# Moving the small tiles to the front of SBUF with a pad, and keeping the zeros of the idle products in the output tile

**Profile.** One profiled execution on the slowest core, in us unless ns is written; L12 is line 12 of the kernel. 1 busy time (PEld: TensorE's weight loads), 2 busy tenths in 40 slices (PEclk: granted clock), 3 DMA queues, 4 the chain that ended last, 5 costly groups with the idle time before them and its releaser, 6 DMA issues.

```text
span 433.0 us, 8037 instructions
## 1 busy us (share of the span) xinstructions
PE 422.3 (98%) x3054; PEld 395.0 (91%) x3054; DVE 282.7 (65%) x369; ACT 230.1 (53%) x302; POOL 4.9 (1%) x9
## 2 busy tenths in 40 slices
PE   6899999999999999999999999999999999999995
PEld 4899999999999999999999999999999999999995
DVE  6898684876667476576567847477656656665552
ACT  5686574555556445464545645346554544555431
POOL 3100000000000000000000000000000000000000
PEclk9999999999999999999999999999999999999999
DMA  4774442283444344124545323424334444332001
GB/s 156 309 254 164 180 182 88 97 324 117 156 137 152 127 145 147 66 81 148 195 145 173 103 99 110 145 81 145 136 100 149 167 146 147 95 124 74 2 0 50
DMA packets 14077, 58.62 MB, mean 135 GB/s; under 512 B 1377, under 2 KB 3681, under 8 KB 14049
## 3 DMA queue, kind: packets, MB, share of 16 engines
q1 hardware_dynamic: 14048, 58.24, 38.7%
HBM read 56.14 MB, written 2.10 MB: 134 GB/s over the span
## 4 chain that ended last, share of the span: by engine, by line
PE 96%; DVE 1%; DMA 1%; ACT 0%; issue 0%; SPq 0%
PE out_ps L528 10%; PE out_ps L527 10%; PE gate_ps L526 10%; PE out_ps L526 10%; PE gate_ps L527 10%; PE gate_ps L528 10%; PE up_ps L527 10%; PE up_ps L526 10%; PE up_ps L528 10%; PE l_ps L526 1%; PE l_ps L527 1%; PE l_ps L528 1%; DMA x_in<-x 1%; DVE x L420 0%; DVE prob L366 0%
## 5 line engine op out<-in xcount | busy, mean ns | idle before, releaser
L387 DVE TENSOR_TENSOR w_lo<-w_raw,w_hi 128x1536 fp32r<-128x1536 f32 x64 | 112.2, 1753 | 4.8 <-ACT w_hi L289 4.7
L296 ACT ACTIVATE gelu<-gate_ps 128x512 f32<-128x512 f32 x96 | 57.2, 596 | 102.0 <-PE gate_ps L528 102.0
L289 ACT ACTIVATE w_hi<-w_raw 128x1536 fp32r<-128x1536 f32 x64 | 94.7, 1480 | 0.1
L459 DVE SCALAR_TENSOR_TENSOR hid<-gelu,route_w,up_ps 128x512 f32<-128x512 f32 x64 | 47.8, 746 | 71.3 <-PE up_ps L528 45.3
L308 ACT ACTIVATE hid_hi<-hid 128x512 fp32r<-128x512 f32 x96 | 60.6, 631 | 61.4 <-DVE hid L456 43.2
L387 DVE TENSOR_TENSOR hid_lo<-hid,hid_hi 128x512 fp32r<-128x512 f32 x96 | 66.0, 687 | 19.0 <-ACT hid_hi L308 19.0
L528 PE MATMUL out_ps<-hid_hi,w_hi 128*128 128x256 f32 x256 | 72.2, 282 | 0.0
L527 PE MATMUL out_ps<-hid_lo,w_hi 128*128 128x256 f32 x256 | 72.0, 281 | 0.0
L526 PE MATMUL out_ps<-hid_hi,w_lo 128*128 128x256 f32 x256 | 72.0, 281 | 0.0
L526 PE MATMUL gate_ps<-x_hi,w_lo 128*128 128x256 f32 (+1 forms) x256 | 71.4, 279 | 0.1
L527 PE MATMUL gate_ps<-x_lo,w_hi 128*128 128x256 f32 (+1 forms) x256 | 71.1, 278 | 0.0
(11 more groups left out here) (78 smaller groups left out, 616.4 us busy)
## 6 DMA issues: line engine op xcount, KB each, us to landing
w_raw<-experts SPq DMA_DIRECT2D x64, 768.0 KB, 4.4
s_raw<-shared SPq DMA_DIRECT2D x8, 384.0 KB, 3.2
x_in<-x SPq DMA_DIRECT2D x4, 512.0 KB, 4.8
outT<-y SPq DMA_DIRECT2D x8, 256.0 KB, 2.9
small_in<-small SPq DMA_DIRECT2D x1, 293.0 KB, 2.8
base<-base_wT SPq DMA_DIRECT2D x1, 256.0 KB, 4.3
```

Of the source, the lines that this page charges most:

```text
L289: nc.scalar.activation(w_hi[:, r % SPLIT, :], w_raw[:, r % RAW, :], ACT.Copy).then_inc(w_hi_done, 1)
L296: nc.scalar.activation(gelu[:, s % 2, :], gate_ps[s % 2][:], ACT.Gelu_apprx_tanh) \
L387: return nc.vector.tensor_tensor(out, value, hi.bitcast(F32), ALU.subtract)
L459: ins = nc.vector.scalar_tensor_tensor(hid[:, s % 2, :], gelu[:, s % 2, :], w, up_ps[s % 2][:], ALU.mult, ALU.mult)
```

**Old kernel.**

- time, median of 3 runs: 435.33 us (435.17 to 435.81)
- the profiled execution, span: 433.0 us
- TensorE matmul busy: 422.3 us (98%), 3054 instructions
- TensorE weight load busy: 395.0 us (91%)
- VectorE busy: 282.7 us (65%)
- ScalarE busy: 230.1 us (53%)
- TensorE's idle time ahead of groups: layer 0, first gate, idle products: 3.0, 1.7 and 1.1 us
- DMA, mean rate: 135 GB/s
- chain that ended last: TensorE 96%, VectorE 1%, DMA 1%

**Task.**

```python
# layer 0: w = cond_8
out = einsum('btc,oc->bto', x, W_base) + b_base
lora = einsum('bter,eor,be->bto', einsum('btc,erc->bter', x, As), Bs, w)
x = x + out + lora * 2.0
# layer 1: dense_w holds the two largest softmax shares of cond_8 for each item, normalised
def mlp(x, g, u, d): return einsum('bsi,ih->bsh', gelu(x @ g) * (x @ u), d)
x = x + sum_e(dense_w[:, e] * mlp(x, gate[e], up[e], down[e])) + mlp(x, shared_gate, shared_up, shared_down)
```

**Modification.** The small tiles (inputs of the routing and the routing's own) are allocated first. Behind them comes a tile of 54 floats for each partition that nothing uses. Then come the tiles that TensorE reads and the large ones, whose sizes are all multiples of 1024 bytes for each partition, so that each of the tiles that TensorE reads starts at a multiple of 1024 bytes. The tile `idle` (512 bytes) goes: the idle products read their bf16 zeros from the first 512 bytes of `y`, which VectorE first writes at the end of the first pair. No instruction is added, taken away or reordered on any engine; the memset of the zeros writes 128 fp32 elements and no longer 256 bf16 ones.

```diff
--- before.py
+++ after.py
@@ -54,6 +54,7 @@
     AHEAD = 2
     TOP = 8
     WARM = 18
+    SPARE = 54
     X_STEP, LORA_STEP, W_STEP, L0_STEP, X1_STEP = 3, 6, 8, 11, 13
 
     def step_of(r):
@@ -77,11 +78,20 @@
             return ctx.enter_context(nc.semaphore(name))
 
 
-        x_in = sb("x_in", [P, ITEMS * IC])
-        x_hi, x_lo = sb("x_hi", [P, ITEMS * IC], F32R), sb("x_lo", [P, ITEMS * IC], F32R)
         small_in = sb("small_in", [P, B_AT + H])
         bias, mix = small_in[:, BIAS_AT:MIX_AT], sb("mix", [P, B])
         a_raw, b_raw = small_in[:, A_AT:B_AT], small_in[:, B_AT:B_AT + H]
+        table = sb("table", [P, 4])
+        logits = small_in[:, LOGITS_AT:A_AT].rearrange("p (b e) -> p b e", e=E)
+        shifted, prob = sb("shifted", [P, B, E]), sb("prob", [P, B, E])
+        top_logit, total, both = (sb(n, [P, B, 1]) for n in ("top_logit", "total", "both"))
+        top = sb("top", [P, B, TOP])
+        top_e = sb("top_e", [P, B, TOP], U32)
+        share, share_mix, route_w = (sb(n, [P, B, 2]) for n in ("share", "share_mix", "route_w"))
+        sb("to_the_next_kilobyte", [P, SPARE])
+
+        x_in = sb("x_in", [P, ITEMS * IC])
+        x_hi, x_lo = sb("x_hi", [P, ITEMS * IC], F32R), sb("x_lo", [P, ITEMS * IC], F32R)
         a_hi, a_lo = sb("a_hi", [P, H], F32R), sb("a_lo", [P, H], F32R)
         mixed_b_hi, mixed_b_lo = sb("mixed_b_hi", [P, 2 * H], F32R), sb("mixed_b_lo", [P, 2 * H], F32R)
         base = sb("base", [P, KH * H])
@@ -90,15 +100,6 @@
         w0_hi, w0_lo = sb("w0_hi", [P, 2, KH * H], F32R), sb("w0_lo", [P, 2, KH * H], F32R)
         x1 = sb("x1", [P, 2 * ITEMS * IC])
         x1_hi, x1_lo = sb("x1_hi", [P, 2 * ITEMS * IC], F32R), sb("x1_lo", [P, 2 * ITEMS * IC], F32R)
-        table = sb("table", [P, 4])
-
-        logits = small_in[:, LOGITS_AT:A_AT].rearrange("p (b e) -> p b e", e=E)
-        shifted, prob = sb("shifted", [P, B, E]), sb("prob", [P, B, E])
-        top_logit, total, both = (sb(n, [P, B, 1]) for n in ("top_logit", "total", "both"))
-        top = sb("top", [P, B, TOP])
-        top_e = sb("top_e", [P, B, TOP], U32)
-        share, share_mix, route_w = (sb(n, [P, B, 2]) for n in ("share", "share_mix", "route_w"))
-        idle = sb("idle", [P, T], BF16)
 
         s_raw = sb("s_raw", [P, CW])
         s_hi, s_lo = sb("s_hi", [P, CHUNKS, CW], F32R), sb("s_lo", [P, CHUNKS, CW], F32R)
@@ -108,6 +109,7 @@
         hid = sb("hid", [P, 2, PT])
         hid_hi, hid_lo = sb("hid_hi", [P, HB, PT], F32R), sb("hid_lo", [P, HB, PT], F32R)
         y = sb("y", [P, KH, PT])
+        idle = y[:, 0, 0:T // 2].bitcast(BF16)
 
         def bank(name):
             return ctx.enter_context(nc.psum_tensor(name, [P, PT], F32))
@@ -237,7 +239,7 @@
         @block.gpsimd
         def _(pool):
             nc.gpsimd.memset(table[:], 0.0).then_inc(table_set, 1)
-            nc.gpsimd.memset(idle[:], 0.0).then_inc(idle_set, 1)
+            nc.gpsimd.memset(y[:, 0, 0:T // 2], 0.0).then_inc(idle_set, 1)
             for i in range(ITEMS):
                 pool.wait_ge(x_hi_done, i + 1)
                 c = slice(i * IC, (i + 1) * IC)
@@ -647,7 +649,7 @@
 
             pe.wait_ge(idle_set, 1)
             for _ in range(WARM):
-                nc.tensor.matmul(out_ps[0][:, 0:T], idle[:, 0:P], idle[:], start=True, stop=True)
+                nc.tensor.matmul(out_ps[0][:, 0:T], idle[:, 0:P], idle, start=True, stop=True)
             pe.wait_ge(a_hi_done, 1)
             pe.wait_ge(a_lo_done, 1)
             lora(0)
```

**Effect.** Run time went up by 2.7%.

The changed kernel takes 447.23 us (445.73 to 448.78, 4 runs) against 435.25 us of the kernel before in the same comparison: ratio 1.0266, 95% interval 1.0232 to 1.0300. It is 12 us slower.

What follows compares the result with a forecast made beforehand. TensorE, busy 422.3 of 433.0 us, was taken to set the time, with its 3054 instructions unchanged and only their pace open. The terms summed to 0 us, so likeliest 435.2 us, range 418 to 437 us.

Steps and rivals of the forecast that it cites:

- the excess belongs to the switch of weights and stays: sum 0 us: TensorE's products: time above the full-clock 106.7 ns per 256 columns comes from switching weights, not start addresses; change 0 us.
- aligned reads give 15 us back: Some 2304 routed-weight products of 256 columns: unaligned reads cost 6.6 ns each; 15 us back, 420 us, nearly as likely.
- other engines' traffic isn't the cause: Down products: they keep to 120 ns while VectorE sat idle for 1.33 us, so other engines' traffic doesn't slow them.
- The strongest way to a slower kernel: 1536 gate and up products: equal offsets meet in one SBUF part, 113.3 to 119 ns, 9 us, 444 us; slower 0.13.

**Why the prediction was wrong.**

**No change was forecast, 435.2 us, and the kernel takes 447.23 us.** The main cause is that the change gave all tiles that TensorE reads one and the same offset modulo 1024. Weights and moving operands of a product then start at equal addresses modulo 512 (half of the weight slices lie 512 bytes into their tile, and their pace is the same), and a float32r product of 256 columns takes 120.0 ns from start to start instead of 113.3 (gate and up of the experts). That is 7.6 us over the kernel, net of what the 512-column products gained; the other 4.2 us were lost at one jump of TensorE's loop. With all tiles that follow x1, the weights and hid tiles among them, moved 832 bytes on (so that x1, the input of gate and up, was again 192 bytes from the weights, modulo 1024), and everything else of the change kept, the kernel took 435.96 us and the products 113.3 ns again.

**The step that failed** is "the excess belongs to the switch of weights and stays: sum 0 us". It was read off layer 0, whose moving operand was held to be at a multiple of 1024 and which was no faster than the rest. Two things were wrong with that. The allocation doesn't start at zero: `x_hi` starts at 128 modulo 1024, as the pad needed for the multiples of 1024 shows (the small tiles and the pad take 896 modulo 1024, each tile rounded up to 32 bytes). And a pace that doesn't improve when one operand is aligned says nothing on the two operands together. Layer 0's operands were 352 bytes apart and its 24 products took 2.82 us; with equal offsets they took 2.87, so they too had a little to lose. The trace before had the better comparison: the gate and up products and the down products of the same expert read the same weight tiles with the same number of columns, and differ by 113.3 against 118 to 120 ns; their moving tiles were 192 bytes and 0 bytes from the weights. With the hid tiles of the kernel before moved 192 bytes on, and nothing else changed, its down products too took 113.3 ns and the kernel 432.02 us.

**That aligned reads give 15 us back**, to 420 us, was held nearly as likely as no change. Alignment by itself gave nothing: with the pad left out, so that all offsets were 800 and no longer 0, the changed kernel took 448.25 us with the same 120.0 ns.

**That other engines' traffic isn't the cause** was right: at the end of the kernel before, from 426.33 to 427.65 us, the down products kept to 120 ns, with VectorE idle up to 427.62, ScalarE since 425.6 and no DMA packet moving. The Trainium skill, "SBUF — State Buffer", section "Who interferes with whom", says that TensorE has two read ports of SBUF, one for the moving operand and one for weight loads, independent of each other. For the other engines the traces agree. For the two ports among themselves they don't: moving the weights and the tiles behind them against x1, with no other change, took the time from about 447 to 436 us.

**The strongest way to a slower kernel**, that weights and moving operands at equal offsets meet in the same part of SBUF, had the right condition, with a chance of 0.13 for slower; that they meet in one part of SBUF is not shown, only that the pace hangs on their distance. It was sized at 9 us, 1536 products at 5.7 ns. Measured are 8.5 us in these products, 0.7 in the experts' down products and 0.7 in the shared down products, LoRA and layer 0; the products of 512 columns in the shared gate and up gave 2.3 us back (233.3 to 226.7 ns), which the sum didn't have. Together that is the 7.6 us.

**The other 4.2 us were in no sum.** At the head of the third pair, where TensorE's loop jumps back, the changed kernel waits 2.3 us for nothing that the profile shows, and then runs eight products at 0.42 to 0.43 us each, the 1.2 GHz level, before the clock is back. With TensorE's loop written out the changed kernel took 443.09 us and the kernel before 435.53: the jump cost the one 4.1 us and the other nothing, and the 7.6 us between them are the pace. The DMA view of the stretch from 222 to 318 us shows in the changed kernel what it doesn't in the kernel before, where the instruction queue moved nothing:

```profile
q8 instruction: 8, 0.13, 0.5%
```

So in the kernel before the second pass of the loop ran on the instructions of the first, and in the changed one some were fetched again. The view doesn't say for which engine; that they were TensorE's is argued from the wait that went with its loop. The Trainium skill, "Runtime: NRT & Kernel Launch", section "Instruction fetch mechanics", says that instructions come in blocks of 16 KiB and that a taken branch whose target isn't in the current window of two pages has to fetch it first. The sizes agree (0.31 MB in 19 packets before, 0.44 MB in 27 after), and so does the changed kernel. The kernel before does not: it took the same jump without a fetch, though a pass is longer than two pages (with TensorE's loop written out in the changed kernel, 6 packets, 0.10 MB, moved in that stretch, three times the two pages). Why the target was no longer held in the changed kernel is open. The wait came in the two profiled executions with TensorE's loop whose gate and up products of 256 columns are 120.0 ns apart (the changed kernel, with and without its pad), and in none where they are 118.3 ns apart or less; the instructions are the same in all of them. That a slower pace brings it was not tried by itself.

**What to carry to other kernels.**

Where TensorE is the bound and switches weights with each product, look at the start-to-start time of each kind of product, not at the recorded length: a difference between two kinds with equal columns and the same weights, as here between up and down products, can be a matter of the operands' addresses, and an unused tile between them tests it. Padding every tile to the same round number is not a neutral tidying; try a few hundred bytes between the weights and the moving tiles, and price short and long products by themselves, since they moved in opposite directions here. When such a trial moves the time by more than the pace accounts for, look at the first row behind each jump back before the rest is put down to the pace.

**What the runs showed of the hardware.**

- The time from start to start of float32r products, by the distance of the start addresses modulo 512 (gate and up): equal offsets 120.0 ns (256 columns) and 226.7 ns (512), at 0 as at 800; weights 32 bytes above the moving operand 118.3 and 233.3; moving operand 192 bytes above the weights 113.3 and 233.3. At 2.4 GHz 256 and 512 columns are 106.7 and 213.3 ns, so 6.6 to 20 ns come on top. The distance is not all of it: 12 LoRA products with both operands at 480 took 1.41 us in the kernel before, 117.5 ns each, and 1.44 us with the hid tiles moved, which left these operands where they were. The mechanism, other distances and the period stay open.
- At the lower level of the clock nothing came on top, with equal offsets too: in the changed kernel 15 layer 0 products of 256 columns took 3.20 us from start to start (12.11 to 15.31), 213.3 ns each, and eight of 512 columns 3.41 us (230.90 to 234.31), 426 ns each, which is one column in each cycle of 1.2 GHz.
- The pace of one group can reach into the next: in the kernel before the first three gate products behind the down products were still 120 ns apart (200.16 to 200.52) before they went to 113.
- A wait of 2.34 us at a jump cost 4.2 us in all, since the clock fell to the 1.2 GHz level behind it.
